# A tenth one-hot feature, a ring of three one-hot buffers, and a rearranged last step in a DLRM tower kernel

## What was changed

A tenth table (feature 8, 1250 rows, ten tiles in four parts) goes from the gathered to the one-hot tables, so a tile has 16 gathers, not 17, and a round has ten items. The ring of one-hot buffers has three places and that of the ids two. The order of comparisons, merges and splits in VectorE's steps changes with it, and so does that of the fetches. The ids lie by round, and those of the first items come as one transfer of two and one of four items. In the last step the last unit of dots writes two other PSUM banks, and TensorE transposes the identity into banks that nobody reads (stay_busy) at three places.

```diff
-SPREAD = (1, 5, 6, 9, 14, 18, 24, 26, 2)
+SPREAD = (1, 5, 6, 9, 14, 18, 24, 26, 2, 8)
...
     PARTS = [{8: ((0, 4), (4, 4)), 10: ((0, 3), (3, 3), (6, 2), (8, 2))}[kt] for kt in KT]
     H0 = [sum(len(p) for p in PARTS[:n]) for n in range(X + 1)]
     H = H0[X]
-    RING = 4
-
-    NB = 3
-    assert X == 9 and NG == 5 and H % RING == 0 and X % NB == 0
+    RING = 3
+
+    NB = 2
+    assert X == 10 and NG == 5 and H % RING == 0 and X % NB == 0
     with ExitStack() as ctx:
         def sb(name, shape, dt=F32):
...
         vec_ps = [ps(f"vec_ps{k}", [P, 512]) for k in range(2)]
         dots_ps = ps("dots_ps", [P, QS, SLOT])
-        row_ps = ps("row_ps", [P, 512])
+        late_ps = ps("late_ps", [P, 2, 512])
+        row_ps = late_ps[:, 0]
         row_of = {LONG: row_ps[:, 0:LONG], SHORT: row_ps[:, LONG:LONG + SHORT]}
-        fetch_ps = ps("fetch_ps", [P, 512])[:, 0:R]
+        fetch_ps = late_ps[:, 1, 0:R]
+
+        last_dots_ps = late_ps[:].rearrange("p k (s c) -> p (k s) c", c=SLOT)
         mlp_ps = [ps(f"mlp_ps{m}", [P, 512])[:, 0:R] for m in range(2)]
         ident_set = sem("ident_set")
...
                 r, k = r + k // X, k % X
                 if r < 0:
-                    if k >= NB:
-                        sp.wait_ge(compared, H0[max(j for j in range(k) if in_ring(j) and j % NB == k % NB) + 1])
+                    sp.wait_ge(compared, H0[(k - NB if k - NB >= NB + M1 else k % NB) + 1])
                 else:
                     done = halves_made(i, r) + H0[k - NB + 1] if k >= NB else halves_made(i, r) - H + H0[X + k - NB + 1]
                     sp.wait_ge(compared, done)
                 sp.dma_start(ids_sb[0:KP, k % NB, :],
-                             ids_by_item[k:k + 1, bass.ds((i * 2 + r + 1) * R, R)].to_broadcast([KP, R])).then_inc(
+                             ids_by_round[bass.ds(i * 2 + r + 1, 1), k * R:(k + 1) * R].to_broadcast([KP, R])).then_inc(
                     ids_in[k % NB], 16)
+            def load_first_ids(n, place, first, items):
+                src = ids_by_round[0:1, first * R:(first + items) * R]
+                sp.dma_start(place[0:KP].rearrange("p k n -> p (k n)"), src.to_broadcast([KP, items * R])).then_inc(
+                    ids_first_in[n], 16)
+
             load_idx(0, 0)
-            for k in range(NB):
-                load_ids(0, -1, k)
+            load_first_ids(0, ids_sb, 0, NB)
             load_table(0)
             load_table(1)
-            src = ids_by_item[NB:NB + M1, 0:R].rearrange("(o k) n -> o k n", o=1)
-            sp.dma_start(ids_first[0:KP], src.to_broadcast([KP, M1, R])).then_inc(ids_first_in, 16)
+            load_first_ids(1, ids_first, NB, M1)
             load_table(2)
             load_dense(0, 0)
             load_idx(0, 1)
...
             load_dense(0, 1)
             load_idx(0, 2)
             load_idx(0, 3)
-            load_ids(0, -1, X)
+            for k in range(NB + M1 + 2, X):
+                load_ids(0, -1, k)
             sp.wait_ge(compared, H0[NB + M1])
             sp.dma_start(staged_piece(DENSE_W), w1_laid[:, 4 * H1:5 * H1]).then_inc(staged[DENSE_W], 16)
             sp.dma_start(w_dense2, w1[D + PAIRS:2 * D + PAIRS, :]).then_inc(dense_w_in, 16)
             sp.dma_start(small[:], small_laid[:, :]).then_inc(mlp_w_in, 16)
-            for k in range(X + 1, X + NB):
+            for k in range(X, X + NB):
                 load_ids(0, -1, k)
             def load_last_w1():
...
                         last = pe.transpose(vec_ps[kk % 2][:, n * P:(n + 1) * P], rows[u][:, s, :], ident[:])
                     last.then_inc(transposed, 1)
-            def dots(i, v, u):
+            def dots(i, v, u, place=dots_ps):
                 vs = vecs[v // 2][:, v % 2]
                 first = static(i) and i == 0 and v == 0
                 if u == 0:
...
                         pe.wait_ge(fetched, items_made(i, v // 2))
                     if first:
                         pe.wait_ge(pads_zero, 2)
-                if not (first and u == 0):
+                if place is last_dots_ps:
+
+                    pe.wait_ge(fetched, items_made(i, v // 2))
+                elif not (first and u == 0):
                     pe.wait_ge(inter_by_act, i * (4 * NA) + v * NA + u * PER_UNIT)
                     pe.wait_ge(inter_by_dve, i * (4 * ND) + v * ND + u * PER_UNIT)
                 for h in range(2):
                     for n in range(QS):
                         b = u * UNITS * 2 * QS + h * 2 * QS + n * 2
-                        last = pe.matmul(dots_ps[h * 64:h * 64 + 64, n, 0:PAIR],
+                        last = pe.matmul(place[h * 64:h * 64 + 64, n, 0:PAIR],
                                          vs[:, b:b + 2, :].rearrange("p b f -> p (b f)"), vs[:, b:b + 2, 0:N],
                                          start=True, stop=True)
                     last.then_inc(dots_done, 1)
...
                     last = pe.matmul(mlp_ps[0][0:1], w3_sb[:, k:k + 1], h2_sb[:, k, :],
                                      start=(k == 0), stop=(k == M2 - 1))
                 last.then_inc(y_done, 1)
+
+            def stay_busy(bank, n):
+
+                for _ in range(n):
+                    pe.transpose(bank[:, 0:P], ident[:], ident[:])
             pe.sem_inc(transposed, groups_of(0))
...
                     layer1(*prev, 3)
                 transpose_rows(i, v + 1, (2, 3, 4))
                 fetch(i, r, 3)
+                fetch(i, r, 4)
                 dots(i, v + 1, 0)
-                fetch(i, r, 4)
+                fetch(i, r, 5)
                 if prev:
                     layer2(*prev, 0)
-                fetch(i, r, 5)
+                fetch(i, r, 6)
                 dots(i, v + 1, 1)
-                fetch(i, r, 6)
+                fetch(i, r, 7)
                 if prev:
                     layer2(*prev, 1)
-                fetch(i, r, 7)
+                fetch(i, r, 8)
                 if prev:
                     layer3(*prev)
-                fetch(i, r, 8)
+                fetch(i, r, 9)
             def last_step(i):
                 transpose_rows(i, 2, range(NG))
...
                 layer1(i, 0, 3)
                 transpose_rows(i, 3, (2,))
                 layer2(i, 0, 0)
+
+                stay_busy(late_ps[:, 1], 14)
+                transpose_rows(i, 3, (3,))
                 layer2(i, 0, 1)
-                transpose_rows(i, 3, (3, 4))
+                stay_busy(late_ps[:, 1], 4)
+                transpose_rows(i, 3, (4,))
                 dots(i, 3, 0)
+                dots(i, 3, 1, last_dots_ps)
                 layer3(i, 0)
-                dots(i, 3, 1)
+
+                stay_busy(vec_ps[0], 20)
                 layer1(i, 1, *range(M1))
                 layer2(i, 1, 0)
                 layer2(i, 1, 1)
...
                     rectify1(*prev, 2, 3)
                 else:
                     split(DENSE_W)
-                    split(LAST_W)
                 split_input(i, v)
                 take_vectors(i, v + 1, 3)
-                copy_fetched(i, r, 3)
+                copy_fetched(i, r, 3, 4)
                 take_products(i, v + 1, 0)
-                copy_fetched(i, r, 4, 5)
+                copy_fetched(i, r, 5, 6)
                 take_products(i, v + 1, 1)
-                copy_fetched(i, r, 6)
+                copy_fetched(i, r, 7)
                 if prev:
                     rectify2(*prev, 0, 1)
+                else:
+                    split(LAST_W)
                 split_input(i, v + 1)
-                copy_fetched(i, r, 7, 8)
+                copy_fetched(i, r, 8, 9)
             def last_step(i):
                 take_vectors(i, 2, 0, 2, 4)
...
                 take_vectors(i, 3, 1)
                 rectify1(i, 0, 3)
                 split_input(i, 2)
+                take_vectors(i, 3, 3)
                 rectify2(i, 0, 0, 1)
-                take_vectors(i, 3, 3)
                 take_products(i, 3, 0)
-                take_products(i, 3, 1)
+                take_products(i, 3, 1, last_dots_ps)
                 split_input(i, 3)
                 rectify1(i, 1, *range(M1))
                 rectify2(i, 1, 0, 1)
...
                 if prev:
                     take_vectors(i, v, 1, 3)
                     compare(i, r, 1)
-                    compare(i, r, 2)
+                    compare(i, r, 2, 0, 1)
                 else:
                     compare(0, -1, 0)
-                    compare(0, -1, 1)
+                    compare(0, -1, 1, 0, 1)
                     make_mask()
                     split(0)
                     for k in range(1, X):
+                        compare(0, -1, k, 1, RING)
                         split(k)
+                        compare(0, -1, k, RING)
                         if k + 1 < X:
-                            compare(0, -1, k + 1)
+                            compare(0, -1, k + 1, 0, 1)
                         if k == 5:
                             take_vectors(i, v, 1)
                     take_vectors(i, v, 3)
```

(57 more changed lines are left out.)

## The program it belongs to

```python
e = jnp.stack([tbl_f[ids[:, f]] for f in range(26)], axis=1)      # 2048 x 26 x 128, f32
combined = concatenate([r_dense_features[:, None, :], e], axis=1) # 27 vectors of 128 per item
interactions = einsum('bnd,bmd->bnm', combined, combined)         # 27 x 27 dot products
z = concatenate([r_dense_features, interactions[:, TRIU_I, TRIU_J]], axis=1)
h = concatenate([z, r_dense_features], axis=1)                    # 2048 x 607
h = maximum(h @ W_top1 + b_top1, 0)                               # 512
h = maximum(h @ W_top2 + b_top2, 0)                               # 256
y = h @ W_top3                                                    # 2048 x 1
```

## The kernel as it stood

| | |
|---|---|
| median of 3 runs | 494.77 us (492.78 to 499.47) |
| the profiled execution | 496.0 us, span 494.3 us |
| TensorE busy (PE) | 412.9 us, 84% |
| VectorE busy (DVE) | 338.2 us, 68% |
| ScalarE busy (ACT) | 215.1 us, 44% |
| GpSimd busy (POOL) | 400.1 us, 81%, in the first 37 of 40 slices |
| indirect gathers, L370 | 272, 977 ns each |
| memset behind each gather, L359 | 272, 493 ns each |
| one-hot comparisons, L722 | 154, 1132 ns each |
| granted TensorE clock, mean | 0.976 of full speed |

### Its profile

How to read it: one execution, slowest core, us unless ns; L and a number is a source line. 1 busy time by engine, 2 the same in 40 slices (tenths; PEclk the granted TensorE clock), 3 DMA queues, 4 the chain that set the end, 5 groups by cost and what they waited for, 6 DMA issues and landing times.

```text
span 494.3 us, 12190 instructions
## 1 busy us (share of the span) xinstructions
PE 412.9 (84%) x4160; PEld 383.1 (78%) x4160; DVE 338.2 (68%) x777; ACT 215.1 (44%) x719; POOL 400.1 (81%) x553
## 2 busy tenths in 40 slices
PE   0357794879899998998999998999899999898766
PEld 0256784878888897888888998889888888788665
DVE  5459788777577847777688748776788658755430
ACT  1154254434535344444535355434544454536331
POOL 7989999898898898898898898898898898891000
PEclk9999897999989998999999999999999999999979
DMA  6984224322122232323222322223232323210000
GB/s 158 223 216 131 76 62 121 91 69 77 51 68 66 71 71 51 74 60 82 53 67 67 83 55 69 66 61 76 52 73 64 78 52 73 62 50 12 1 3 0
DMA packets 26042, 36.24 MB, mean 73 GB/s; under 512 B 8053, under 2 KB 19996, under 8 KB 25985
## 3 DMA queue, kind: packets, MB, share of 16 engines
q0 software_dynamic: 8704, 17.84, 16.0%
q1 hardware_dynamic: 17281, 17.66, 13.1%
HBM read 35.47 MB, written 0.01 MB: 72 GB/s over the span
## 4 chain that ended last, share of the span: by engine, by line
PE 44%; DVE 18%; ACT 13%; issue 13%; another core or an unknown queue 5%; DMA 4%; SPq 2%; DVEq 0%; ACTq 0%
PE dots_ps L426 17%; PE fetch_ps L440 16%; ACT inter L608 10%; DVE onehot L722 8%; DVE inter L771 6%; PE mlp_ps L463 5%; PE vec_ps L405 4%; DMA vecs<-in_tbl 3%; PE mlp_ps L472 2%; DVE vecs L562 2%; ACT vecs L582 2%; SPq L248 1%; DVE t_lo L736 1%; DMA h_sb<-in_W_top_laid 1%
## 5 line engine op out<-in xcount | busy, mean ns | idle before, releaser
L370 POOL DMA_INDIRECT rows<-in_tbl,idx_sb x272 | 265.7, 977 | 45.5 <-POOL y_wide L359 43.7
L440 PE MATMUL fetch_ps<-onehot,t_hi 125*128 125x256 f32 x592 | 155.9, 300 | 48.8 <-ACT vecs L582 26.6
L771 DVE COPY_PREDICATED inter<-mask,dots_ps 27x64 f32<-27x64 int32 (+2 forms) x512 | 106.1, 207 | 95.0 <-ACT inter L608 72.9
L722 DVE TENSOR_TENSOR onehot<-ids_sb,row_ps 125x1024 fp32r<-125x1024 int32 (+2 forms) x154 | 165.6, 1132 | 6.0 <-DMA ids_sb<-in_ids_by_item 4.1
L440 PEld LDWEIGHTS fetch_ps<-onehot,t_hi 125*128 125x128 f32 x592 | 117.0, 198 | 61.7 <-issue 40.8
L608 ACT COPY inter<-dots_ps 27x64 f32<-27x64 f32 (+1 forms) x512 | 102.5, 200 | 107.8 <-PE dots_ps L426 63.5
L440 PE MATMUL fetch_ps<-onehot,t_lo 125*128 125x256 f32 x592 | 148.7, 288 | 0.0
L359 POOL MEMSET y_wide<- 64x448 f32 x272 | 134.2, 493 | 0.2
L426 PE MATMUL dots_ps<-vecs 128*64 128x54 f32 x2048 | 119.9, 223 | 4.5 <-DVE inter L771 2.8
L426 PEld LDWEIGHTS dots_ps<-vecs 128*64 128x64 f32 x2048 | 115.8, 138 | 9.3 <-issue 4.6
L440 PEld LDWEIGHTS fetch_ps<-onehot,t_lo 125*128 125x128 f32 x592 | 117.1, 198 | 0.0
(11 more groups left out here) (35 smaller groups left out, 168.5 us busy)
## 6 DMA issues: line engine op xcount, KB each, us to landing
ids_sb<-in_ids_by_item SPq DMA_DIRECT2D x71, 125.0 KB
rows<-in_tbl,idx_sb POOLq DMA_INDIRECT x272
vecs<-in_tbl SPq DMA_DIRECT2D x8, 448.0 KB
rows<-in_r_dense_features SPq DMA_DIRECT2D x16, 64.0 KB
h_sb<-in_W_top_laid SPq DMA_DIRECT2D x2, 512.0 KB
vecs<-in_tbl SPq DMA_DIRECT2D x1, 560.0 KB
w_sb<-in_W_top SPq DMA_DIRECT2D x1, 512.0 KB
w_sb<-in_ids_by_item SPq DMA_DIRECT2D x1, 500.0 KB
```

Source lines behind the costliest of these rows:

```text
L370: nc.gpsimd.indirect_dma_start(out=rows[v % 2][:, s, :], out_offset=None, in_=tables[f - 1][:, :], in_offset=bass.IndirectOffsetOnAxis(ap= ...
L440: last = pe.matmul(fetch_ps, part[0:KP, T0[k] + t, :], part_buffer(k, h)[0:KP, t - a, :], start=(t == 0 and part is t_hi), stop=(t == KT[k ...
L722: dve.tensor_tensor(part_buffer(k, h)[0:KP, 0:n], home.rearrange("p (o r) -> p o r", o=1).to_broadcast([KP, n, R]), row_of[KT[k]][0:KP, a: ...
L771: dve.copy_predicated(inter_of(u, q, g, a, n), mask[g * 32:g * 32 + N, a:a + n].rearrange("p (j s) -> p j s", s=1).to_broadcast([N, n, QS] ...
```

## A guess before measuring

The prediction took TensorE's own order of work, not GpSimd's gathers, as the bound. From 495 us it added 76 (six middle steps) and 8 (first step), less 4 (last step), for 575 us; it predicted 573 us, range 543 to 596.

## Measured

Change in run time: +23.6%.

The changed kernel takes 613.8 us (median of 10 runs, 610.15 to 617.44) against 496.98 us of the kernel before in the same rounds: a ratio of 1.236, with a 95% interval of 1.231 to 1.241. The profiled execution has a span of 607.3 us. Kernels of the experiments ran on other chips of the kind, where the kernel before took 486 us, so their ratios are what compares. The kernel before was traced only on the first chip; a step length of an experiment set beside one of the kernel before carries this difference of 10 us in the whole, up to 1.7 us a step if all of it lay in the six middle steps.

What follows compares the result with a forecast made beforehand.

Steps and rivals of the forecast that it cites:

- The bound: Steady stretch: TensorE's own order of work limits, not GpSimd's gathers, so the 26 us of gathers removed buy little.
- The stalls: End of a step: 4.5 us before item 7's second half, 3.6 us holding fetch 8; dots' end to step's end 17.8 us.
- the length of a middle step, 67 us: Each of six middle steps grows from 54.5 us by about 12.5 to 13 us, to 67; six by 76 us.
- the slow layer 1: Last step: some of layer 1's slow-clock start goes, part of the -4 us.
- The terms that were too large: Middle step: +8.3 us from dots' end to step's end, +2.9 fetch 4, +1.6 item 6, +0.5 item 2, -0.3 transposes.
- the three places: Middle step: items 7 and 8 compared late, within +8.3 us behind the dots; item 6 behind the first merge, +1.6 us.
- The 2.9 us named for fetch 4 with its copy wait: Middle step: fetch 4 and its wait for the copy now stand ahead of dots, +2.9 us.
- the half microsecond for item 2: Middle step: item 2's second half is compared only behind a merge, +0.5 us.
- The first step, +8 us forecast: First step: same stalls and one more table, but sooner ids and less waiting for the last weights; about +8 us.
- The earlier ids: First step: it gets its ids sooner, an unsized gain within the +8 us.
- The wait for vectors held up by the last weights: First step: it waits less for the last weights, an unsized gain within the +8 us.
- The last step, -4 us forecast: Last step: the 2.38 us wait before the final dots goes, and some of layer 1's slow-clock start; -4 us.

## Afterwards

### Why the direction and the stalls were right and the size was not

Some terms first. An item is one small table's share of a round; its table is read by one-hot matmuls (a fetch), each part of which needs a comparison that VectorE has made. Dots are the matmuls between a tile's 27 vectors. The merge is VectorE's work on their results, and split_input is its work on the dense layers' input. A middle step is one of the six between the first and the last.

**The main cause.** The change puts comparisons of VectorE behind work that TensorE itself has to deliver first: the second half of item 7 behind the merge of a step's last dots, item 8 behind split_input, item 6 behind the first merge. The wanted part then comes late, and the engines run one after another. With item 7, item 8 and the first half of item 6 compared early again, and the tenth table and the ring of three kept, the kernel took 523.5 us, 1.080 times the kernel before in place of 1.236: two thirds of the loss is gone, and a middle step falls from 70.2 us to 56.5 us, against 54.5 us before.

**The bound.** The prediction said that gathers were not the limit, so 16 fewer would buy little. The traces agree: in the six middle steps before the change, TensorE's waits with a named releaser are all for copies of VectorE and ScalarE (21.7 us), none for a gather, and in the changed kernel GpSimd waits 117.2 us for TensorE. No run takes gathers away alone.

**The stalls.** It placed a 4.5 us stall ahead of item 7's second half and one of 3.6 us ahead of item 8, and 17.8 us from the last dots to the end of a step. The trace shows 4.38 and 3.33 us, so the stalls were right in place and in size. The stretch to the end of the step is 21.6 us, and 17.2 us with the clock held up by unread transposes in the waits. Undone one at a time the kernel took 556.4 us (item 7) and 563.1 us (item 8) where before took 486.2 us; each cures its own wait and leaves the other. One reading was off by a little: the dots before the change end at 263.10 (259.35 and 3.75), not at 262.95, so the merge is done 4.3 us behind them, and it is with 4.3 that the stall comes to the 4.5 us stated.

**The failed step: the length of a middle step, 67 us.** The sum priced every instruction behind a stall at full clock. The step took 70.2 us. With 70 unread transposes in the three waits of each step and nothing else changed it took 64.4 us, and the kernel 1.176 times the time before. The difference of 5.8 us, 35 us over six steps, is for the most part TensorE at 1.2 GHz: 0.52 of full speed was granted in the stretch behind the 4.4 us wait, and layer 2 took 3.51 us in place of 1.89. Slower matmuls alone are 27 us of it, 4.5 a step (345.2 us busy at a granted clock of 0.92, against 318.0 us for the same matmuls at 1.00 in the kernel with the order put back). The Trainium skill ("TensorE: Matmul & The Clock Gate", "What's actually happening") says that the gate lets the clock run at half rate after idleness and at full rate once the array is busy. The trace agrees in this: 0.52 was granted behind the 4.4 us wait, and 1.00 over the six steps once the waits were filled with matmuls. The prediction used this effect for the last step, where it counted the slow layer 1, and left it out of the six steps where it made new waits. At 1.176 times the 497 us before, the changed kernel would have taken an estimated 585 us, within the range of 543 to 596 us.

**The terms that were too large.** At full clock a step grew by 9.9 to 11.2 us, not by 12.5 to 13, so the oversized terms hid part of the missing clock. By the traces the 15.7 us of a step split so: 2.0 us come with the tenth table, the ring of three and what else the change brings (the kernel with the order put back), 7.9 us with the waits that the order makes (64.4 less 56.5), where 9.9 were forecast for the three places, and 5.8 us with the clock and the rest said above. The traces are of different chips; if the chip makes the difference, 1.3 to 1.7 us belong to the first share and not to the last. The 2.9 us named for fetch 4 with its copy wait, and the half microsecond for item 2, did not come in full: with the order put back TensorE's busy time in a step is 2.5 us longer than before (318.0 against 302.9 us over six), and its idle time 0.5 us shorter (3.5 against 4.0).

**The first step, +8 us forecast, +23.1 us measured.** This is the second term that was mis-sized, by 15 us. Its first dots start at 63.93 us in place of 58.94. The earlier ids that were counted on gave nothing: the first comparison starts at 7.09 us, before at 5.47, and the first fetch at 15.03 against 14.74. The wait for vectors held up by the last weights, hoped to vanish, fell only from 6.41 to 4.36 us. From the first dots on the step took 67.2 us in place of 49.1. In that time TensorE waits 15.0 us for one-hot parts (2.58, 2.75, 4.06 and 5.07 us the longest) where it waited 0.8 us, and is busy for 45.1 us in place of 37.3, for 19 more matmuls and at a granted clock of 0.85 in place of 0.93. With the order put back the step ends at 124.4, and 7.4 us of such waits and 45.8 us of busy time at 0.86 remain. No run takes apart why these remain, nor the first 5 us.

**The last step, -4 us forecast, -3.9 us measured.** Its last dots follow the ones before without the 2.38 us wait, and layer 1 starts at full clock behind 20 unread transposes. The same 55.2 to 55.3 us stands in every kernel with this last step; in the kernel before with the late order alone it is 58.0, so some of the 3.9 may be the chip and not the change.

In sum, the six steps, the first and the last were forecast at +76, +8 and -4 us, and the traces show +93.8, +23.1 and -3.9 us: 113.0 us in place of 80. The kernel took 613.8 us where 573 us was forecast.

**Order and ring together.** Two of the late places alone (the half item behind the merge, the next item behind split_input), put into the kernel before with its nine tables and ring of four, cost 61 us (547.2 against 486.2), 7.4 us a step by traces of different chips; in the changed kernel the three are worth 13.7 us a step. The order is enough to make the loss. What share of the difference is item 6, the tenth table's comparisons, or the ring, no run tells apart.

### What to carry to other kernels

When an engine's program is reordered, follow each thing that the bounding engine waits for back through the programs of the others: a producer placed behind work that needs the consumer's own latest output turns overlap into a chain, and no busy share shows it beforehand (VectorE went from 68% to 60% busy while becoming what TensorE waits for). A smaller ring need not force that: here a place was free for item 7's second half as soon as item 6's first half was used, ahead of the merge, and the kernel with that half compared there ran in 556.4 us with its ring of three. Price what follows a new stall of TensorE at the lower clock if rows of the same kernel show the clock falling after such a wait; that was 4.5 to 5.8 of 15.7 us a step here.

### What was not expected of the hardware

- 70 extra f32 transposes a step (0.12 us each) in TensorE's waits made the kernel 5% faster (1.176 times the kernel before, against 1.236), at a granted clock of 1.00 over 386 us, with no real work changed.
- The clock fell behind waits of quite different length, and not at the same distance. Behind the wait of 4.38 us, and behind one of 3.46 us in the kernel with item 7's second half compared ahead of the merge, matmuls followed one another every 0.21 us in place of 0.12 from the start (granted clock 0.57 from 305.30 to 307.00, after 1.00 in the wait itself). Behind the one of 2.08 us they ran at full speed for a microsecond and then every 0.21 us (granted clock 0.50 from 316.20 to 317.80). The prediction had none of these.
- The first ids in one transfer of 2 KB pieces were used 1.6 us later than three transfers of 1 KB pieces before (7.09 against 5.47 us). The tables' transfers behind it were also issued sooner, at 1.70 in place of 2.42 us; no run tells the two apart.
